# A hybrid attention and state-space layer on 8 cores: driven input of six scan units from TensorE, and new orders of the engines

## The edit

Units 2, 4 and 6 of sequence 0 and units 1, 3 and 5 of sequence 1 get their driven input from TensorE. It turns delta*u once for each sequence (`duT`), and multiplies it with diagonal matrices whose diagonal is a row of B; ScalarE writes these, four of 128 x 128 for a unit (`diag`), as the identity scaled by one column of the turned B. The `b` steps of these units fall away. The last cube of the inverse takes all 72 columns instead of 8. All four orders are new, in the attention part too; a few semaphores are merged. The diff, cut to its core:

```diff
@@ orders, scan part
+PE_UNITS = ((2, 4, 6), (1, 3, 5))
 "PE": (from duT/0 on; before it the order of the attention part is changed as well)
-        x2T/0 proj/1 f/1 delta/0 norm/1 bc/0 conv/1 res/1 x2T/1 b.0/0 c.0/0 b.1/0 delta/1 bc/1 c.1/0 b.0/1 sum.0/0 b.2/0 ...
+        c.0/0 delta/1 b.1/0 bc/1 c.1/0 sum.0/0 drive.2/0 c.2/0 duT/1 b.0/1 b.3/0 sum.1/0 c.0/1 sum.2/0 drive.1/1 c.1/1
+        c.3/0 drive.4/0 b.2/1 c.4/0 sum.0/1 b.5/0 sum.1/1 c.2/1 sum.3/0 drive.3/1 c.5/0 c.3/1 drive.6/0 b.4/1 sum.4/0
+        c.4/1 sum.2/1 c.6/0 drive.5/1 c.5/1 b.7/0 sum.3/1 b.6/1 sum.4/1 c.7/0 c.6/1 sum.5/0 b.7/1 sum.5/1 sum.6/0
+        sum.6/1 c.7/1 sum.7/0 sum.7/1 out/0 out/1 g/0 g/1
 "ACT":
+        bc/0 norm/1 decay.0/0 diag.2/0 conv/1 duT/0 v_gate/1 x2T/1 decay.1/0 res/1 c.0/0 diag.4/0 res_gate/1 delta/1
+        decay.2/0 bc/1 soft/1 diag.1/1 diag.3/1 c.1/0 diag.6/0 c.2/0 decay.0/1 duT/1 decay.3/0 c.0/1 decay.1/1
+        decay.4/0 c.1/1 c.3/0 decay.2/1 decay.3/1 c.4/0 decay.5/0 c.2/1 diag.5/1 c.5/0 c.3/1 decay.4/1 decay.6/0 c.4/1
+        decay.5/1 decay.6/1 c.6/0 decay.7/0 c.5/1 c.6/1 decay.7/1 c.7/0 out/0 out/1
 "POOL": (pickers and mamba_weights now stand ahead of G.0/0)
-        landmarks/0 landmarks/1 G.0/0 G.0/1 ... G.4/0 pickers/0 G.4/1 mamba_weights/0
+        landmarks/0 landmarks/1 pickers/0 mamba_weights/0 G.0/0 G.0/1 ...
 "DVE":
+        soft/1 scan.2/0 drive.0/1 drive.3/0 scan.0/1 scan.3/0 scan.1/1 scan.4/0 drive.2/1 drive.5/0 scan.2/1 scan.5/0
+        scan.3/1 drive.4/1 scan.4/1 scan.6/0 scan.5/1 drive.7/0 drive.6/1 scan.6/1 scan.7/0 drive.7/1 scan.7/1 hc.7/1

@@ buffers
+        diag = [a.rearrange("p (k t n c) -> p k t n c", k=2, t=TT, n=NQ) for a in part(2 * TT * NQ * P)]
+        duT = [a.rearrange("p (t d) -> p t d", t=TT) for a in part(TT * DI)]
+        bT = each("bT", [P, TT, NS])

@@ TensorE
             def cube(b, j):
-                by_head(b, Sz, Sz, first_column(j), E["cube_ps"][b])
+                by_head(b, Sz, Sz, 0, E["cube_ps"][b])
             def bc_rows(b, _):
                 ...
+                for t in range(TT):
+                    for d in range(DT):
+                        mm = pe.matmul(bank(b, 1)[:, T + t * NS:T + (t + 1) * NS], u[b][:, d, t * P:(t + 1) * P],
+                                       wx[:, d, RK:RK + NS], start=(d == 0), stop=(d == DT - 1))
                 mm.then_inc(S["bc_ps"], 1)
+            def turn_du(b, _):
+                pe.wait_ge(S["du_ready"], b + 1)
+                for t in range(TT):
+                    for d in range(DT):
+                        mm = pe.transpose(bank(b, 0)[:, t * DI + d * P:t * DI + (d + 1) * P],
+                                          du[b][:, d, t * P:(t + 1) * P], ident)
+                mm.then_inc(S["duT_ps"], 1)
+            def drive(b, k):
+                pe.wait_ge(E["diag_ready"][b], among(PE_UNITS[b], k) + 1)
+                pe.wait_ge(S["duT_ready"], b + 1)
+                ...
+                    pe.wait_ge(E["h_ready"][b], k)
+                for d in range(DT):
+                    for t in range(TT):
+                        mm = pe.matmul(banks(b, 2, 2)[:, d, :].rearrange("p (n t) -> p n t", t=T)[:, :, t * P:(t + 1) * P],
+                                       duT[b][:, t, d * P:(d + 1) * P], diag[b][:, among(PE_UNITS[b], k) % 2, t, :, :],
+                                       start=True, stop=True)
+                mm.then_inc(E["dBu_ready"][b], 1)
             def pick_c(b, k):
-                pe.wait_ge(E["dBu_ready"][b], k + 1)
+                if k not in PE_UNITS[b]:
+                    pe.wait_ge(E["dBu_ready"][b], k + 1)
+                elif k == 0:
+                    pe.wait_ge(S["bc_ready"], b + 1)
+                else:
+                    pe.wait_ge(E["c_ready"][b], k)

@@ ScalarE
+            def duT_out(b, _):
+                act.wait_ge(S["duT_ps"], b + 1)
+                copy(duT[b][:, :, :], bank(b, 0).rearrange("p (t d) -> p t d", t=TT)).then_inc(S["duT_ready"], 1)
+            def diagonal(b, k):
+                act.wait_ge(S["bc_hi"], b + 1)
+                n = among(PE_UNITS[b], k)
+                if n >= 2:
+                    act.wait_ge(E["dBu_ready"][b], PE_UNITS[b][n - 2] + 1)
+                for t in range(TT):
+                    for j in range(NQ):
+                        ins = copy(diag[b][:, n % 2, t, j, :], ident, scale=bT[b][:, t, NQ * k + j:NQ * k + j + 1])
+                ins.then_inc(E["diag_ready"][b], 1)

@@ VectorE
-                dve_link(dve, dve.tensor_tensor(du[b][:, :, :], delta[b][:, :, :], u[b][:, :, :], ALU.mult))
+                dve.tensor_tensor(du[b][:, :, :], delta[b][:, :, :], u[b][:, :, :], ALU.mult).then_inc(S["du_ready"], 1)
             def drive(b, k):
-                dve.wait_ge(E["b_ps"][b], k + 1)
+                dve.wait_ge(E["b_ps"][b], k + 1 - among(PE_UNITS[b], k))
+                dve.wait_ge(S["du_ready"], b + 1)
```

More of the change, by code:

```diff
@@ L41 @@
     "PE": """
[L42 to L51, removed]
+        x/0 xn/0 x/1 xn/1 landmarks/0 landmarks/1 K/0 v/0 K/1 v/1 N.0/0 N.0/1 N.1/0 N.1/1 NT.0/0 NT.0/1 NT.1/0 NT.1/1
@@ new lines @@
+        sums/0 N_values/0 sums/1 w/0 N_values/1 Y0/0 w/1 L.0/0 turn_weights/0 Y0/1 square.0/0 square.0/1 fold_back/0
+        cube.0/0 cube.0/1 square.1/0 square.1/1 cube.1/0 LT.0/0 cube.1/1 square.2/0 square.2/1 cube.2/0
+        fold_projections/0 L.1/0 square.3/0 cube.2/1 cube.3/0 L.0/1 square.3/1 square.4/0 LT.1/0 cube.3/1 cube.4/0
+        square.4/1 square.5/0 LT.0/1 L_sums/0 cube.5/0 L.1/1 cube.4/1 L_values/0 proj/0 square.5/1 f/0 LT.1/1 cube.5/1
+        L_sums/1 L_values/1 norm/0 conv/0 proj/1 x2T/0 res/0 f/1 delta/0 bc/0 norm/1 conv/1 duT/0 res/1 x2T/1 b.0/0
@@ L52 @@
+        c.0/0 delta/1 b.1/0 bc/1 c.1/0 sum.0/0 drive.2/0 c.2/0 duT/1 b.0/1 b.3/0 sum.1/0 c.0/1 sum.2/0 drive.1/1 c.1/1
+        c.3/0 drive.4/0 b.2/1 c.4/0 sum.0/1 b.5/0 sum.1/1 c.2/1 sum.3/0 drive.3/1 c.5/0 c.3/1 drive.6/0 b.4/1 sum.4/0
+        c.4/1 sum.2/1 c.6/0 drive.5/1 c.5/1 b.7/0 sum.3/1 b.6/1 sum.4/1 c.7/0 c.6/1 sum.5/0 b.7/1 sum.5/1 sum.6/0
+        sum.6/1 c.7/1 sum.7/0 sum.7/1 out/0 out/1 g/0 g/1
     """,
     "ACT": """
-        x/0 rstd0/0 x/1 xn/0 xn/1 landmarks/0 q/0 q/1 v/0 landmarks/1 K_exp/0 K_exp/1 v/1 N.0/0 N.1/0 NT.0/0 N.0/1
@@ L55 @@
[L55 to L59, removed]
@@ L60 @@
-        decay.4/1 decay.5/0 c.3/1 decay.5/1 c.4/0 c.4/1 decay.6/0 c.5/0 decay.7/0 decay.6/1 c.5/1 c.6/0 decay.7/1
-        c.6/1 c.7/0 out/0 out/1
+        x/0 rstd0/0 xn/0 x/1 xn/1 landmarks/0 q/0 q/1 landmarks/1 v/0 v/1 K_exp/0 K_exp/1 N.0/0 N.0/1 N.1/0 N.1/1
+        NT.0/0 NT.0/1 NT.1/0 NT.1/1 w/0 w/1 turn_weights/0 Yc.0/0 Yc.0/1 Yc.1/0 Yc.1/1 L_sub.0/0 Yc.2/0 Yc.2/1 LT.0/0
+        fold_back/0 fold_projections/0 Yc.3/0 Yc.4/0 L_sub.1/0 Yc.3/1 LT.1/0 Yc.4/1 L_sub.0/1 Yc.5/0 LT.0/1 Yc.5/1
+        L_sub.1/1 proj/0 LT.1/1 stats/0 norm/0 conv/0 v_gate/0 res/0 proj/1 res_gate/0 x2T/0 delta/0 stats/1 soft/0
@@ L62 @@
+        bc/0 norm/1 decay.0/0 diag.2/0 conv/1 duT/0 v_gate/1 x2T/1 decay.1/0 res/1 c.0/0 diag.4/0 res_gate/1 delta/1
+        decay.2/0 bc/1 soft/1 diag.1/1 diag.3/1 c.1/0 diag.6/0 c.2/0 decay.0/1 duT/1 decay.3/0 c.0/1 decay.1/1
+        decay.4/0 c.1/1 c.3/0 decay.2/1 decay.3/1 c.4/0 decay.5/0 c.2/1 diag.5/1 c.5/0 c.3/1 decay.4/1 decay.6/0 c.4/1
+        decay.5/1 decay.6/1 c.6/0 decay.7/0 c.5/1 c.6/1 decay.7/1 c.7/0 out/0 out/1
     """,
     "POOL": """
-        landmarks/0 landmarks/1 G.0/0 G.0/1 G.1/0 G.1/1 G.2/0 G.2/1 G.3/0 G.3/1 G.4/0 pickers/0 G.4/1 mamba_weights/0
@@ L65 @@
-        G.5/0 G.5/1 proj/0 proj/1 ffn1/0 ffn1/1 scan.0/0 scan.1/0 scan.0/1 scan.1/1 scan.2/0 scan.2/1 scan.3/0
-        scan.3/1 scan.4/0 scan.4/1 scan.5/0 scan.5/1 scan.6/0 scan.6/1 scan.7/0 out/0 out/1
+        landmarks/0 landmarks/1 pickers/0 mamba_weights/0 G.0/0 G.0/1 G.1/0 G.1/1 G.2/0 G.2/1 G.3/0 G.3/1 G.4/0 G.4/1
+        G.5/0 proj/0 ffn1/0 G.5/1 proj/1 ffn1/1 scan.0/0 scan.1/0 scan.2/0 scan.0/1 scan.1/1 scan.3/0 scan.4/0
+        scan.2/1 scan.3/1 scan.5/0 scan.4/1 scan.5/1 scan.6/0 scan.6/1 scan.7/0 out/0 out/1
@@ L67 @@
     """,
     "DVE": """
[L69 to L78, removed]
+        xn/0 xn/1 pool/0 pool/1 landmarks/0 landmarks/1 K/0 K/1 N.0/0 N.0/1 N.1/0 N.1/1 K_sum/0 NT.0/0 NT.0/1 NT.1/0
@@ new lines @@
+        K_sum/1 NT.1/1 sums/0 w/0 sums/1 w/1 Y0/0 L.0/0 Y0/1 S.0/0 L_sub.0/0 S.0/1 cube.0/0 cube.0/1 S.1/0 S.1/1
+        cube.1/0 cube.1/1 S.2/0 S.2/1 cube.2/0 L.1/0 S.3/0 L_sub.1/0 cube.2/1 cube.3/0 L.0/1 S.3/1 S.4/0 L_sub.0/1
+        cube.3/1 cube.4/0 S.5/0 S.4/1 L_sums/0 cube.5/0 L.1/1 cube.4/1 L_values/0 L_sub.1/1 proj/0 S.5/1 ffn1/0
+        stats/0 cube.5/1 norm/0 L_sums/1 conv/0 L_values/1 cut_v/0 proj/1 u/0 cut_res/0 ffn1/1 stats/1 sres/0 delta/0
+        norm/1 soft/0 conv/1 bc/0 cut_v/1 drive.0/0 u/1 scan.0/0 cut_res/1 drive.1/0 scan.1/0 delta/1 sres/1 bc/1
@@ L79 @@
+        soft/1 scan.2/0 drive.0/1 drive.3/0 scan.0/1 scan.3/0 scan.1/1 scan.4/0 drive.2/1 drive.5/0 scan.2/1 scan.5/0
```

(63 more changed lines are left out.)

## The computation

```
x = x + attention(layernorm(x))            # Nystrom attention, 16 heads, 64 landmarks, 6 iterations of an inverse
x = x + ffn(layernorm(x))
x = x + mamba(layernorm(x))                # below
x = x + ffn(layernorm(x))

# mamba: d_in = 256, 16 states, 256 steps of t
x_conv = silu(conv(x_)); delta, Bm, Cm = split(x_conv @ W_x); delta = softplus(delta @ W_dt + b_dt)
deltaA = exp(delta[..., None] * A)         # (t, d, n)
dBu    = delta[..., None] * Bm[:, :, None, :] * u[..., None]
state  = deltaA_t * state + dBu_t          # for each t; y_t = sum over n of state * C_t
y = (y + u * D) * silu(res); return y @ W_out
```

## Where the time went without the edit

| | |
|---|---|
| time, median of 3 runs | 173.79 us (171.65 to 174.87) |
| the profiled execution's own time | 173.9 us |
| its span, slowest core (all cores) | 172.1 us (169.0 to 172.1) |
| busy: TensorE, VectorE, ScalarE, GpSimd | 139.3, 135.9, 83.0, 63.8 us |
| chain that ended last, by engine | PE 40%, DVE 32%, issue 15%, ACT 10%, POOL 2% |

### One profiled run, no edit

One profiled execution on the slowest core, in us unless ns is written; L12 is line 12 of the kernel. 1 busy time (PEld: TensorE's weight loads), 2 busy tenths in 40 slices (PEclk: granted clock), 3 DMA queues, 4 the chain that ended last, 5 costly groups with the idle time before them and its releaser, 6 DMA issues.

```text
span 172.1 us, 3588 instructions; the slowest of 8 cores (169.0 to 172.1 us)
## 1 busy us (share of the span) xinstructions
PE 139.3 (81%) x1459; PEld 93.4 (54%) x1459; DVE 135.9 (79%) x215; ACT 83.0 (48%) x185; POOL 63.8 (37%) x58
## 2 busy tenths in 40 slices
PE   7999989999999999977884756578975758846992
PEld 2586656878999768464473624333542223322482
DVE  1648996568565597696589799999799999999874
ACT  2263594244241616233076786698838437920010
POOL 6022000042564597010010003137739569568230
PEclk9999999999999999995799996996999999999999
DMA  5770000000000000000000000000000000000002
GB/s 120 182 170 4 4 0 4 0 6 6 4 0 4 4 4 0 4 0 0 4 0 0 0 0 4 0 0 0 0 4 0 0 0 2 0 0 0 0 0 61
DMA packets 5008, 2.53 MB, mean 15 GB/s; under 512 B 2112, under 2 KB 4736, under 8 KB 4992
## 3 DMA queue, kind: packets, MB, share of 16 engines
q1 hardware_dynamic: 4992, 2.31, 6.0%
HBM read 2.05 MB, written 0.26 MB: 13 GB/s over the span
## 4 chain that ended last, share of the span: by engine, by line
PE 40%; DVE 32%; issue 15%; ACT 10%; POOL 2%; DVEq 0%; POOLq 0%; ACTq 0%
PE PS L467 11%; DVE arena L1231 9%; PE PS L618 6%; ACT arena L754 3%; ACT arena L838 3%; PE PS L516 3%; PE PS L356 2%; DVE PS L1215 2%; PE PS L509 2%; PE PS L349 2%; DVE conv L1157 2%; POOL work L937 2%; DVE arena L1103 1%; DVE work L1080 1%; PE PS L503 1%
## 5 line engine op out<-in xcount | busy, mean ns | idle before, releaser
L958 POOL TENSOR_TENSOR arena<-arena,c_sb 128x1024 f32<-128x1024 f32 x15 | 35.0, 2352 | 32.9 <-DVE arena L1231 24.1
L1231 DVE TENSOR_TENSOR_SCAN arena<-arena,PS 128x1024 f32<-128x1024 f32 x16 | 35.9, 2273 | 0.1
L618 PE MATMUL PS<-arena,tb 128*128 128x512 f32 x64 | 31.2, 616 | 0.0
L467 PE MATMUL PS<-work 64*64 64x72 f32 (+1 forms) x832 | 29.5, 223 | 0.8 <-DVE work L1080 0.8
L467 PEld LDWEIGHTS PS<-work 64*64 64x64 f32 x832 | 27.4, 133 | 5.0 <-issue 4.2
L838 ACT ACTIVATE arena<-delta,negA 128x255 f32<-128x255 f32 x64 | 26.7, 497 | 4.3 <-DVE arena L1231 4.3
L937 POOL TENSOR_TENSOR work<-work 128x576 f32<-128x576 f32 (+1 forms) x12 | 14.6, 1227 | 35.6 <-DVE work L1072 35.6
L592 PE MATMUL PS<-bcs,pick_s 128*128 128x256 bf16 x64 | 12.1, 288 | 19.2 <-DVE PS L1215 11.0
L592 PEld LDWEIGHTS PS<-bcs,pick_s 128*128 128x128 bf16 x64 | 5.3, 101 | 30.9 <-DVE PS L1215 14.9
L1215 DVE TENSOR_TENSOR PS<-PS,du 128x1024 f32<-128x1024 f32 x16 | 18.9, 1219 | 1.2 <-PE PS L592 1.1
L618 PEld LDWEIGHTS PS<-arena,tb 128*128 128x128 f32 x64 | 11.4, 197 | 9.5 <-issue 8.2
(11 more groups left out here) (176 smaller groups left out, 228.3 us busy)
## 6 DMA issues: line engine op xcount, KB each, us to landing
df<-in_dft SPq DMA_DIRECT2D x1, 320.0 KB, 4.6
xin<-in_L_attn_a_x SPq DMA_DIRECT2D x1, 256.0 KB, 3.4
win<-in_L_attn_b_W_in SPq DMA_DIRECT2D x1, 256.0 KB, 5.4
convw_b<-in_L_attn_b_conv_w SPq DMA_DIRECT2D x1, 256.0 KB, 5.6
out_x<-x SPq DMA_DIRECT2D x2, 128.0 KB, 1.8
wqkv<-in_L_attn_a_W_attn SPq DMA_DIRECT2D x1, 192.0 KB, 5.3
tb<-in_tab SPq DMA_DIRECT2D x1, 154.0 KB, 3.4
wout<-in_L_attn_b_W_out SPq DMA_DIRECT2D x1, 128.0 KB, 5.2
```

The lines of the kernel that those rows point to most:

```text
L467: mm = pe.matmul(pairs(b)[h, q, c0:ZC], lhs[b][h, q, 0:NL], rhs[b][h, q, c0:ZC], start=True, stop=True)
L618: mm = pe.matmul(bank(b, 0), ident, hc[b][:, k % 2, :, n, :], start=(k == 0 and n == 0), stop=(k == NU - 1 and n == NQ - 1))
L958: pool.tensor_tensor(hc[b][:, k % 2].rearrange("p d n t -> p d (n t)"), hst[b][:, k % 2].rearrange("p d n t -> p d (n t)"), c_sb[b][:, k % ...
L1231: dve.tensor_tensor_scan(flat(hst[b][:, k % 2]), flat(dA[b][:, k % 2]), flat(driven(b)), 0.0, ALU.mult, ALU.add).then_inc(E["h_ready"][b], 1)
```

## Forecast, written ahead of the run

VectorE was taken to bound the scan part. 173.8 us less 7.3 for products, plus 2 for TensorE waits and 2.3 for late decays, was written as 171.2, less 0.4 for GpSimd: 170.8 us, range 166.5 to 175.0 us.

## On the chip

New time over old: 0.9458, so faster.

The changed kernel takes 163.12 us (median of 4 runs, 162.85 to 163.51); the kernel before took 172.94 us (median of 4, 171.65 to 174.87) beside it. The ratio is 0.9458, 95% interval 0.9377 to 0.9539: 5.4% faster, where 170.8 us and a range down to 166.5 us had been forecast.

A forecast was written before the change was run, and what follows sets the result against it.

The forecast's parts named there:

- the attention part: Attention part, ahead of sequence 0's turn into the scan part: same steps in another order, counted as nothing or a few tenths.
- ScalarE's delay: Scan part, 110 to 120 us: four to five sets of diagonals make sequence 1's decays 2 to 3 us late; 2.3 us added.
- the wait for TensorE: Scan part: TensorE's fixed order and one buffer per driven input make scans wait behind sums; about 2 us given back.
- Six products of 1.219 us off VectorE: Scan part: six of sixteen products of B with delta*u leave VectorE, at 1.219 us each, saving 7.3 us.
- A product costs TensorE 1.72 us: Scan part: four f32 matmuls of 256 columns per product, about 1.72 us, less 0.39 us for one saved spreading of B.
- The pile of sums in the tail: End of the scan part: sums pile up behind the last units on TensorE; counted within the 2 us given back.
- GpSimd's weight work out of the inverse's way: Attention part: GpSimd's weights no longer stand in the way of the inverse, taken as a gain of 0.4 us.
- the forecast's 4.3 us given back: Scan part: 2 us for waits on TensorE's fixed order plus 2.3 us for late decays of sequence 1.

## Looking back

### Why the prediction was wrong

The main cause of the 5.4% (172.94 us before, 163.12 us after) is that two things came together, and that the orders made both pay. Six of sixteen products of 1.2 us left VectorE, the engine that sets the scan part, and TensorE made them underneath other scans, so that the stretch of the scans got 5.4 to 7.0 us shorter; and the attention part's new orders took TensorE's waits away, so that sequence 0 came to its state-space part 3.5 us earlier. The two were run apart, each against the kernel before: the attention part's orders alone gave 168.19 us, the scan part's change alone 166.61 us, against 173.86 us. By the medians of the eight cores' spans they nearly add up: 3.9 and 5.7 us apart, 9.2 us together. By the measured times they come to more apart, 5.7 and 7.3 us, than the 9.8 us of the changed kernel; in many runs of the kernel before, one to three cores ended some 2.5 us behind the others, and the time is that of the slowest.

With the new attention orders in all four, the scan part measured:

| | all sixteen products on VectorE | six of them on TensorE |
|---|---|---|
| old orders of the scan part | 168.19 us | 179.48 us |
| new orders of the scan part | 175.72 us | 163.12 us |

Each half of the scan part's change alone makes the kernel slower, by 11.3 us and by 7.5 us, and both together make it 5.1 us faster. (The changed kernel's 163.12 us was measured beside a kernel before of 172.94 us; the other three beside one of 173.9 us. The first of the four lacks the wider last cube and the merged semaphores. Both mixed kernels have their steps placed by hand, and a better placing may exist for each.) In the traces, the stretch from the second delta*u (the input of all products of sequence 1) to the last scan took 45.9 us before, 38.9 to 40.6 us after, 50.7 us with the new orders and all products on VectorE, and 53.5 us with the old orders and six products on TensorE.

The range began at 166.5 us. The forecast was too slow in two steps, the attention part and ScalarE's delay; a third, the wait for TensorE, had the mechanism right and came in this size on some of the cores only. Point by point:

- *Six products of 1.219 us off VectorE are worth 7.3 us, since VectorE has no gaps.* Right: the stretch got 6.8 us shorter on a core where TensorE's granted clock stayed full, and the scan part's change with the old attention orders took 166.61 us, ratio 0.9627 (0.9565 to 0.9689).
- *A product costs TensorE 1.72 us, and both engines become full.* Right but for 0.2 us: 1.9 us each, and both engines at 9.6 to 10.0 us of each 10 us from 120 to 150 us.
- *About 2 us are given back, as TensorE works in a fixed order and has no slack.* This was right on half of the cores and failed on the others. On the slowest core one scan waited 1.7 us for a product that stood behind two sums, as the step had said, and the stretch got 5.4 instead of 7.3 us shorter; this was so on the four cores whose granted clock was 0.83 from 110 to 120 us (1.5 to 1.7 us of wait). On the cores where it was 1.00, a scan waited 0.2 us at most for a product and some 0.4 us were given back. So a full engine alone did not make the other wait. The pile of sums in the tail did not come: from the last scan to the end it was 13.3 us before and 13.5 us after. Making the products 8 us cheaper in bf16 left the time where it was, 162.87 us, at a lower clock. The fixed order is a real danger, as 179.48 us in the old orders show: there a scan waited 4.55 us behind a sum and another product. The diff shows where each product stands. In the new order at least one scan of the other sequence, or as much other work, lies on VectorE between the scan that frees a sequence's buffer and the scan that reads the new product, 2.3 us against 1.9 us for the product; in the old order nothing lies between sequence 1's first two scans. Walking the written orders with these durations would have told this, but for the clock.
- *ScalarE's diagonals delay the decays of sequence 1 by 2 to 3 us.* This step failed. The price was right, 1.25 us a set, and on the core shown ScalarE is full from 100 to 120 us. But no wait of VectorE for ScalarE is in its trace from 98 to 153 us. From the first delta*u to the first scan, where the first set is made, it took 6.8 us before and 6.9 us after on cores with the same granted clock of 1.00, and 8.0 us in both kernels at 0.79. From the first to the second delta*u it took 15.6 us before and 16.2 us after on the core of the changed kernel with a granted clock of 1.00 in the whole of it. So of the 2.3 us at most 0.6 us came. Why the decays came in time was not tested by itself.
- *The attention part has the same set of steps and TensorE nearly full, so its new order is worth nothing or some tenths.* This step failed too, and by most. "Nearly full" left about 5.6 us of waits before sequence 0's state-space part, and the new orders took some 3 of them: TensorE was busy 75.56 us of 81.2 before and 75.12 us of 77.7 after. Those orders alone gave 168.19 us, ratio 0.9707 (0.9632 to 0.9782). The list of TensorE's waits by releaser would have shown most of them; the forecast went by busy time only.
- *GpSimd's weight work out of the inverse's way is worth 0.4 us.* Not seen: moved alone it gave 1.0022 (0.9976 to 1.0068).

The sum itself has a slip: 173.8 - 7.3 + 2 + 2.3 is 170.8, not 171.2, and 170.4 with the 0.4 us taken off. So of the forecast's 4.3 us given back 1 us at most came where the clock was full, and 0.6 us at most beside 1.9 us on the slowest core, and 3.5 to 5 us for the attention part had been left out. The Trainium skill, page "TensorE: Matmul & The Clock Gate", section "Architectural detail: the array is 16× 32×32, not 1× 128×128", says that TensorE's queue can pull weight loads ahead of running matmuls, and that VectorE's and ScalarE's are strictly first in, first out. The trace agrees: in those 4.55 us no matmul passed another, and the first weight load of the product ahead began at 113.60 us, while the skip term's matmuls ran until 113.98 us. In a kernel with written orders it is the place in the list, not the load of the engine, that decides whether a wait can come.

### What to carry to other kernels

When work moves from a full engine to one that is then full as well, ask where each moved piece stands in the other engine's list: count what is ahead of it there, and what the first engine has to do meanwhile. The offload and its order are one change: here the new order alone cost 7.5 us and the offload alone 11.3 us, and both together gained 5.1 us, so an offload that disappoints in the old order has not been tested yet. And where the same steps come in another order, read the list of waits by releaser, not the busy share: 3 us of 5.6 us of waits were to be had on an engine that is 93% busy. Compare stretches of two traces only on cores with the same granted clock in them; a loss of 1.2 us here looked like the price of new work and was the clock's.

### What the hardware showed beside this

TensorE's granted clock fell after stretches with many waits, and so made a bad order worse. In the kernel with all products on VectorE in the new orders, core 1, TensorE was busy for 4.71 us of the stretch from 100 to 110 us; in the two stretches after it the granted clock fell to 0.84 and 0.66 of full speed, parts of them at 1.2 GHz instead of 2.4 GHz. The columns are the stretch, its length, the busy us and instructions of TensorE's matmuls, its weight loads, VectorE, ScalarE and GpSimd, then the granted clock, the share of DMA and GB/s:

```profile
100.00:110.00 10.00, 4.71 (x19) 2.01 (x17) 9.83 (x12) 5.03 (x12) 4.53 (x2) 0.99 0.01 2
110.00:120.00 10.00, 7.10 (x22) 3.04 (x22) 9.57 (x7) 9.27 (x23) 4.72 (x2) 0.84 0.00 0
120.00:130.00 10.00, 8.87 (x21) 4.58 (x22) 9.38 (x6) 5.05 (x12) 6.67 (x3) 0.66 0.01 2
```

In the kernel with six products on TensorE in the old orders, the four matmul instructions of one sum took 3.62 us from 109.34 us on and 1.88 us elsewhere. The granted clock was 0.50, which is 1.2 GHz, from 109.3 to 113 us, and TensorE had been busy 2.11 of the 5.3 us before. The Trainium skill, page "TensorE: Matmul & The Clock Gate", section "Part 1: The HAM clock gate (the "warmup" mystery)", describes this as a gate whose default is throttled and which activity releases; the traces agree.

A fall also comes to a good order, and not to all cores. In the changed kernel TensorE was busy for 8.15 us from 100 to 110 us on core 0 and for 8.13 us on core 1; in the 10 us after, the granted clock was 0.83 on core 0 and 1.00 on core 1. Core 0 then waited 1.7 us for a product, and ended 1.7 us later than core 1 (161.5 and 159.8 us).

Over the cores, the mean granted clock was 0.98 to 0.99 in the changed kernel, 0.96 to 0.98 before, and 0.93 to 0.96 in the two kernels that were slower than before. How much of their loss is the clock's and how much the order's was not taken apart.
